# A chain of layers with a GRU: the first 256 tokens of layer 0 in two halves, and the GRU six slots earlier

**Profile.** The page is one execution under the profiler, slowest core; times in us unless marked ns, Lnnn a source line. Parts: engine busy times, 40 slices in busy tenths (PEclk is TensorE's granted clock), DMA queues, the critical chain, the costliest instruction groups (busy, mean ns, idle before and its releaser), DMA issues.

```text
span 569.2 us, 25245 instructions
## 1 busy us (share of the span) xinstructions
PE 548.2 (96%) x11090; PEld 410.3 (72%) x11090; DVE 342.0 (60%) x1178; ACT 270.1 (47%) x939; POOL 55.6 (10%) x79
## 2 busy tenths in 40 slices
PE   8989899999999999999999999999899999999997
PEld 8877666676677666665666666666698898898996
DVE  2784656865454556565665672696894754756414
ACT  2354565555655456564665666667523323311110
POOL 4220011000000000000000000000402402313310
PEclk9999999999999999999999999999999999999999
DMA  9498000002003223032230204325002003012000
GB/s 251 84 307 283 4 5 5 5 5 78 3 5 97 42 78 59 4 96 41 79 59 4 78 5 151 91 63 180 10 12 102 8 4 112 8 26 95 6 1 9
DMA packets 56070, 36.33 MB, mean 64 GB/s; under 512 B 30696, under 2 KB 49688, under 8 KB 55448
## 3 DMA queue, kind: packets, MB, share of 16 engines
q1 hardware_dynamic: 53552, 33.94, 21.1%
q10 hardware_dynamic: 2408, 0.78, 0.7%
HBM read 34.06 MB, written 0.64 MB: 61 GB/s over the span
## 4 chain that ended last, share of the span: by engine, by line
PE 74%; DVE 13%; DMA 4%; ACT 4%; issue 3%; SPq 1%; POOL 1%; DVEq 0%; POOLq 0%
PE U L1566 30%; PE Y L1566 30%; PE HH L1566 6%; PE ZR L1566 4%; PE M L1566 3%; DVE acc_a L955 2%; DMA l_bc<-dw 2%; DMA l_bc<-dmix 1%; DVE rh L955 1%; DMA dmix<-mix_turned 1%; DVE x L947 1%; DVE cmp_a L947 1%; SPq L546 1%; ACT cand_keep L774 1%; DVE cmp_b L947 1%
## 5 line engine op out<-in xcount | busy, mean ns | idle before, releaser
L1566 PE MATMUL U<-l_x,l_up 128*32 128x256 f32 x2048 | 136.9, 380 | 1.6 <-ACT gated L796 1.6
L796 ACT ACTIVATE gated<-U,b1T 128x256 f32<-128x256 f32 x256 | 106.5, 472 | 0.0
L1566 PEld LDWEIGHTS U<-l_x,l_up 128*32 128x32 f32 x2048 | 60.9, 111 | 20.4 <-ACT gated L796 2.1
L778 ACT ACTIVATE h<-ZR,rnn_b 128x8 f32<-128x8 f32 x128 | 34.2, 267 | 75.7 <-PE ZR L1566 75.7
L1566 PE MATMUL Y<-gated,l_dn 128*32 128x256 f32 x1024 | 68.6, 380 | 0.5 <-DVE product L947 0.5
L1041 DVE TENSOR_TENSOR_SCAN h_gru<-blend,cand_keep 128x32 f32<-128x32 f32 x128 | 28.7, 224 | 62.1 <-ACT cand_keep L774 60.7
L774 ACT ACTIVATE cand_keep<-HH 128x16 f32<-128x16 f32 x128 | 23.9, 187 | 88.4 <-PE HH L1566 88.2
L1566 PEld LDWEIGHTS HH<-rh,gru_u 128*32 128x32 f32 x1024 | 26.5, 108 | 47.3 <-DVE rh L955 41.2
L1566 PE MATMUL U<-scaled_hi,l_up_hi 128*128 128x256 f32 x192 | 57.3, 299 | 0.0
L1566 PE MATMUL U<-scaled_hi,l_up_lo 128*128 128x256 f32 x192 | 54.3, 283 | 0.0
L1566 PE MATMUL U<-scaled_lo,l_up_hi 128*128 128x256 f32 x192 | 54.1, 282 | 0.0
(11 more groups left out here) (275 smaller groups left out, 1083.7 us busy)
## 6 DMA issues: line engine op xcount, KB each, us to landing
l_bc<-dw SPq DMA_DIRECT2D x4, 1536.0 KB, 7.1
stage<-L_ffn_W_dram SPq DMA_DIRECT2D x48, 64.0 KB, 2.3
w_raw<-L_ffn_W_dram SPq DMA_DIRECT2D x12, 256.0 KB, 3.2
l_bc<-dmix SPq DMA_DIRECT2D x9, 256.0 KB, 3.9
l_bc<-dmix SPq DMA_DIRECT2D x3, 768.0 KB, 7.0
l_up<-L_ffn_W_dram SPq DMA_DIRECT2D x1, 2048.0 KB, 9.1
l_up<-L_ffn_w_dram SPq DMA_DIRECT2D x1, 2048.0 KB, 13.9
l_weighted<-dmix SPq DMA_DIRECT2D x3, 512.0 KB, 5.6
```

Source lines behind the costliest of these rows:

```text
L778: nc.scalar.activation(h3[:, at((step + 1) * B, B)], ZR[:, at(step % CT * B, B)], ACT.Tanh, bias=rnn_b[:, 0:1]).then_inc(rnn_h, 1)
L796: last = nc.scalar.activation(gated[:, n % 4, h * N:(h + 1) * N], U[n % 2][:, h * N:(h + 1) * N], ACT.Gelu, bias=b1T[:, col:col + 1])
L1566: return nc.tensor.matmul(out, lhsT, rhs, start=start, stop=stop, skip_group_check=shared)
```

**Old kernel.**

| | before |
|---|---|
| time, median of 3 runs | 571.64 us (571.62 to 571.8) |
| profiled execution | 570.99 us, span 569.2 us |
| TensorE busy | 548.2 us, 96% of the span |
| VectorE, ScalarE busy | 342.0 us (60%), 270.1 us (47%) |
| granted TensorE clock | 1.0 throughout (the full of the two levels, 2.4 GHz) |
| first gates of the GRU on TensorE | at 54.4 us |
| first unit of layer 1 on TensorE | at 120.6 us |
| TensorE's waits for `rh` in the first 140 us | 6.0 us in 14 waits, the longest 0.7 us |

**Computes.**

```python
# layer 0, conditioning: a shared SwiGLU and 2 of 8 experts
shared = silu(xf @ w1) * (xf @ w3) @ w2
s = sigmoid(concat([xf, tf], -1) @ router_W)
...
h = gelu(einsum('nc,ech->enh', xf, W1e)); y = einsum('enh,ehc->enc', h, W2e)
c = (shared + einsum('ne,enc->nc', combine, y)) / 3
# layer 0, ffn: 2 of 8 experts, widths 128 and 256
probs = sigmoid(c @ router_w.T)
...
h = square(relu(einsum('td,edw->tew', c, W1e)))
x = x + einsum('ted,te->td', einsum('tew,ewd->ted', h, W2e), combine)
# layer 1, conditioning: a GRU over the 128 tokens, 8 sequences at once
z = sigmoid(xzt + h @ U_z + vz); r = sigmoid(xrt + h @ U_r + vr)
hh = tanh(xht + r * h @ U + vh); h = (1 - z) * h + z * hh
# layers 1 and 2: top-2 experts of 8 over the GRU's output, then over layer 2's input
# layer 3: h = tanh(x_t @ Wx + b + h @ Wh), then a mixture of 12 experts
```

**Patch.** Chunk 0 of layer 0 is worked as two halves of 128 tokens. A unit c or f of a half takes four groups of 128 hidden features over 128 columns, where C and F take two groups over 256; so a half has three units c and three units f, and the slots of layer 0 stay 48. The order becomes c, c, C0 of chunk 1, f, f, and then the rest of chunk 1's C. The GRU's inputs of chunk 0 come in two halves, at steps 0 and 16. `GRU_SLOT` becomes 14, a step takes 3.75 quarters, and its candidate comes two quarters after its gates (before: 3 and one). The router's products of layer 0 and the Sigmoid behind them move from behind unit 1 to behind unit 0, and the weights of layer 0 have two semaphores in place of one.

```diff
-L0_UNITS = [("C", i, 0) for i in range(6)]
-for k in range(1, CHUNKS):
+HALF = CT // 2
+
+
+def halves(stream, t):
+
+    return [(stream, pair, t) for pair in range(3)]
+
+
+L0_UNITS = halves("c", 0) + halves("c", 1) + [("C", 0, 1)] + halves("f", 0) + halves("f", 1)
+L0_UNITS += [("C", i, 1) for i in range(1, 6)]
+for k in range(2, CHUNKS):
     for u in L0_LATE if k == CHUNKS - 1 else L0_EARLY:
         L0_UNITS += [(u[0], int(u[1]), k if u[0] == "C" else k - 1)]
...
-GRU_SLOT = L0_UNITS.index(("F", 5, 0)) + 5
+GRU_SLOT = L0_UNITS.index(("f", 2, 0)) + 5
...
+GATES = {step * 4 * (A_START - GRU_SLOT) // CT: step for step in range(CT)}
+
+
 def beat(n, quarter):
 
+    if not GRU_SLOT <= n < A_START:
+        return None, None
     g = 4 * (n - GRU_SLOT) + quarter
-    if not GRU_SLOT <= n < A_START or g // 3 >= CT or g % 3 == 2:
-        return None, None
-    return (g // 3, None) if g % 3 == 0 else (None, g // 3)
+    return GATES.get(g), GATES.get(g - 2)
 
...
-                    if quarter == 3 and n == 1:
+                    if quarter == 3 and n == 0:
                         sigmoid_c()
...
+            def add_half(j, t, experts, part, acc, comb, first=False):
+
+                if part >= len(experts):
+                    return
+                if part == 0:
+                    dve.wait_ge(y_full, j + 1)
+                src, weight = Y[j % 2][:, at(part * D, D)], comb[:, at(t * E + experts[part], 1)]
+                if first and part == 0:
+                    ins = ts(acc[:, t, :], src, weight, ALU.mult)
+                else:
+                    ins = stt(acc[:, t, :], src, weight, acc[:, t, :], ALU.mult, ALU.add)
+                if part == len(experts) - 1:
+                    ins.then_inc(y_free, 1)
+                    dve.wait_ge(y_free, j + 1)
+                else:
+                    own(ins)
...
             def finish(n):
 
                 stream, i, k = unit(n)
-                if (stream, i) == ("C", 0):
-                    dve.wait_ge(e_full, k + 1)
-                    stt(silu[:, :], act[:, :], 1.0, U[n % 2][:, :], ALU.add, ALU.mult).then_inc(silu_done, 1)
+                done = gated_by_silu(unit(n))
+                if (stream, i) in (("C", 0), ("c", 0)):
+                    cols = slice(0, N if stream == "c" else 512)
+                    dve.wait_ge(e_full, done)
+                    stt(silu[:, cols], act[:, cols], 1.0, U[n % 2][:, cols], ALU.add, ALU.mult).then_inc(silu_done, 1)
+                if (stream, i) == ("c", 0):
+                    dve.wait_ge(silu_done, done)
+                    stt(gated[:, n % 4, 0:N], silu[:, 0:N], 0.5, U[n % 2][:, N:], ALU.mult, ALU.mult).then_inc(gd_full, 1)
...
                     stt(gated[:, n % 4, :], silu[:, :], 0.5, U[n % 2][:, :], ALU.mult, ALU.mult).then_inc(gd_full, 1)
 
             def add_l0(n, part):
 
                 stream, i, k = unit(n)
-                if not stream or stream not in "CF" or n not in DOWNS:
+                if not stream or stream not in "CFcf" or n not in DOWNS:
                     return
                 j = DOWNS.index(n)
+                if (stream, i) == ("c", 0):
+                    if part == 0:
+                        dve.wait_ge(y_full, j + 1)
+                        v.tensor_copy(acc_a[:, k, :], Y[j % 2][:, 0:D]).then_inc(y_free, 1)
+                        dve.wait_ge(y_free, j + 1)
+                    return
+                if stream == "c":
+                    add_half(j, k, [4 * (i - 1) + e for e in range(4)], part, acc_a, comb_x)
+                    return
+                if stream == "f":
+                    add_half(j, k, [range(4), (4, 5), (6, 7)][i], part, acc_b, comb_f[0], i == 0)
+                    return
...
                 stream, i, k = unit(n - 4)
-                if (stream, i, k) == ("C", 5, 0):
+                half = at(k * P, P)
+                if (stream, i, k) == ("c", 2, 1):
                     dve.wait_ge(m_free, m_of("mid", 2) + 1)
-                if (stream, i, k) == ("C", 5, 1):
+                if (stream, i, k) == ("f", 2, 0):
                     dve.wait_ge(m_free, m_of("mid", 3) + 1)
+                if (stream, i) == ("c", 2):
+                    ts(c0[0][:, half], taken("c_half", k)[:, 0:P], 1.0 / 3.0, ALU.mult).then_inc(m_free, 1)
+                if (stream, i) == ("f", 2):
...
                         finish(n - 1)
-                        if n == 2:
+                        if n == 1:
                             scores_c()
                             route_c(range(TILES), (0,))
-                            add_l0(1, 0)
+                            add_l0(0, 0)
                             route_c(range(TILES), (3, 4, 5))
                     route_f_quarter(n, quarter)
                     if quarter == 2:
                         take_sums(n)
-                    if n != 4:
+                    if n != 3:
                         add_l0(n - 3, quarter)
...
-            def gru_inputs(chunk):
-
-                for g, bank in ((0, ZR[:, 0:N]), (1, HH[:, 0:N]), (2, HH[:, N:2 * N])):
-                    tmm(bank, pair_w[:, g * D:(g + 1) * D].bitcast(F32), sel_pair[:, :].bitcast(F32), g != 2, False, True)
-                    tmm(bank, gru_w[:, g, :], x1[:, at(chunk * N, N)], False, False, True)
+            def gru_inputs(chunk, first, columns, start):
+
+                for g, bank in ((0, ZR[:, at(first, columns)]), (1, HH[:, at(first, columns)]), (2, HH[:, at(N + first, columns)])):
+                    tmm(bank, pair_w[:, g * D:(g + 1) * D].bitcast(F32), sel_pair[:, 0:columns].bitcast(F32), start and g != 2, False, True)
+                    tmm(bank, gru_w[:, g, :], x1[:, at(chunk * N + first, columns)], False, False, True)
 
             def gru_gates_of(step):
                 if step == 0:
                     pe.wait_ge(gru_scaled, 1)
+                    pe.wait_ge(pair_ready, 1)
                 else:
                     pe.wait_ge(gru_h, step)
-                if step == 0:
-                    pe.wait_ge(pair_ready, 1)
-                if step % CT == 0:
+                if step < CT and step % HALF == 0:
+                    pe.wait_ge(m_free, m_of("f_half", step // HALF) + 1)
+                    gru_inputs(0, step * B, P, step == 0)
+                elif step % CT == 0:
                     pe.wait_ge(m_free, m_of("f", step // CT) + 1)
-                    gru_inputs(step // CT)
+                    gru_inputs(step // CT, 0, N, True)
                 h = h_states[:, at((step - 1) % CT * B, B)]
                 for g in (1, 0):
...
                     elif stream == "F":
                         last = tmm(u, l0f_up[:, at((2 * i + h) * P, P)], c0[k % 2][:, :])
+                    elif stream in "cf":
+                        for j in (2 * h, 2 * h + 1):
+                            if stream == "f":
+                                w = l0f_up[:, at((4 * i + j) * P, P)]
+                            else:
+                                w = l0_up[:, 4 * (i - 1) + j, :] if i else l0_w13[:, h, at(j % 2 * P, P)]
+                            last = tmm(U[n % 2][:, at(j * P, P)], w, (xT if stream == "c" else c0[0])[:, at(k * P, P)])
...
             def project_waits(n):
                 stream, i, k = unit(n)
-                if n in (0, 1):
-                    pe.wait_ge(ld_w13[n], 16)
                 if n == 0:
+                    for loaded in ld_w13:
+                        pe.wait_ge(loaded, 16)
                     pe.wait_ge(x_first, 1)
-                if n == 2:
-                    pe.wait_ge(ld_l0, 16 * L0_LOADS)
-                if (stream, i, k) == ("F", 0, 0):
+                if n == 1:
+                    pe.wait_ge(ld_l0_up, 16)
+                if (stream, i, k) == ("f", 0, 0):
                     pe.wait_ge(ld_l0f, 16 * L0F_LOADS)
+                if (stream, i) == ("f", 0):
+                    pe.wait_ge(m_free, m_of("c_half", k) + 1)
                 if (stream, i) == ("F", 0):
                     pe.wait_ge(m_free, m_of("c", k) + 1)
...
                 j = DOWNS.index(n)
                 if j == 0 and 0 in halves:
                     pe.wait_ge(x_rest, 2)
+                    pe.wait_ge(ld_l0, 16 * L0_LOADS)
                 if 0 in halves:
                     wait_hidden(n)
                     if j >= 2:
                         pe.wait_ge(y_free, j - 1)
                 y = Y[j % 2]
+                if stream in "cf":
+                    for part in halves:
+                        for q in (2 * part, 2 * part + 1):
+                            hid = gated[:, n % 4, at(q * P, P)]
+                            if (stream, i) == ("c", 0):
+                                if part == 0:
+                                    last = tmm(y[:, 0:D], hid, l0_w2[:, q, :], q == 0, q == 1)
+                            elif stream == "c":
+                                last = tmm(y[:, at(q * D, D)], hid, l0_dn[:, 4 * (i - 1) + q, :])
+                            elif i == 0:
```

(120 more changed lines are left out.)

1 line of the change is left out of this document (added).

**Predicted.** The tensor engine was taken as the bound, with only its idle time changing: 571.6 - 4.9 (GRU waits) + 0.6 (column parts) + 1.2 (start) = 568.5 us. The forecast was 568.4 us, range 565.8 to 571.2.

**After the run.** New time over old: 1.0107, so slower.

| | before | after |
|---|---|---|
| time, median of 4 runs each | 571.63 us (571.34 to 571.8) | 577.07 us (576.22 to 580.15) |
| ratio after / before, 95% interval | | 1.0107 [1.0081, 1.0133] |
| profiled execution, its span | 570.99 us, 569.2 us | 576.22 us, 573.3 us |
| step 32 of the GRU, the first behind slot 44 (its `reset`) | 120.55 us | 121.86 us |
| step 127 of the GRU, its last | 329.00 us | 333.38 us |

What follows compares the result with a forecast made beforehand.

Steps and rivals of the forecast that it cites:

- TensorE's total of products hardly changes: Whole kernel: same units, 128 GRU steps and set-up, so only the tensor engine's idle time before layer 1's first unit counts.
- Everything behind the first unit of layer 1 moves along: After layer 1's first unit: all later work should shift by the same time as that unit; no separate size given.
- I leave 2 us idle: GRU steps in the first 140 us: 2 us of 6.9 us idle stays, from late scans behind single quarters.
- The chain to `rh` is covered: Between a GRU step's gates and candidate: two quarters, some 1.1 us, should cover the 0.81 us chain through ScalarE and VectorE.
- the sum had 4.9: GRU waits in the first 140 us: a gain of 4.9 us, from 6.9 us idle down to 2 us.
- Six more slots in column parts cost 0.6 us: Six added slots: 24 down products in 32-column parts at 0.29 us instead of 0.27, costing 0.6 us.
- Halving the units costs nothing, the start costs 1.2 us: Layer 0's chunk 0: half-width products take 0.27 us against 0.53; waits for x copies, first Gelu and second half's gating add 1.2 us.
- The rival that the prediction named: GRU steps: ScalarE and VectorE working other units in order keep the 6.9 us gap, giving 573.4 us; any slowdown had chance 0.09.

**Why the prediction was wrong.**

The kernel took 577.07 us instead of 568.4, 1.07% more than before [0.81%, 1.33%].

**The main cause, missing from the sum.** The prediction said that TensorE's total of products hardly changes, so that only its idle time counts, and it summed as idle time waits for other engines and nothing else. That step failed: the delivery of TensorE's own program stood at nothing. It has to arrive too, in packets of 256 instructions over the DMA engines. The change moves the GRU and the products in four column parts, the part of the kernel richest in instructions, from 54 us to 41 us, into the 8 MB of weights of layers 1 and 2 that keep the DMA engines full (share 1.03 to 1.05) until about 56 us. TensorE stopped for 3.40 us from 50.6 us, in the middle of a product, with one instruction packet among 506 of weights; this stop and 14 smaller ones in the traces of its variants each end 1.3 to 1.7 us behind the end of an instruction packet. With TensorE's program kept and layer 2's weights loaded later in 16 pieces, the stop is gone and the ratio to before falls from 1.0107 to 0.9987 [0.9964, 1.001], about 1.2% or 6.9 us (within some 2 us, by the two intervals); the same pieces give the kernel before nothing (1.0002 [0.9977, 1.0028]). With the loads kept and fewer instructions there (whole products up to slot 20) the stop is gone too, 573.33 us; with more of them (column parts from slot 12) there are two stops and 577.73 us.

The 6.9 us are more than the 3.4 of the stop. Part may be the clock: the profiled execution of after had a mean granted clock of 1.0 and took 576.22 us, its other three runs had 0.996 to 0.997, and in the kernel with two stops the clock stood at 0.51, the lower level, for 3 us behind the first. A mean of 0.996 to 0.997 over some 575 us is a loss of about 2 us, an estimate that takes TensorE as the limit throughout. How much of the difference it is was not separated.

**"Everything behind the first unit of layer 1 moves along" failed.** From step 32 to step 127 of the GRU 3.07 us more were lost (1.31 us late at the first, 4.38 at the last), over the same instructions. Of the four stores of routing weights behind which time is lost, three now have an instruction packet 2.1 to 2.5 us behind their start, where it fell 0.1 to 0.3 us behind it, and the load that follows such a store begins 4.5 us after it in place of 3.5. VectorE waits for that load in order (1.47 us at 255.97 for 0.31 before), and the candidate's `rh` waits behind it (1.70 us for 0.54). Three longer waits of this kind make up 2.35 of the 3.07 us. With column parts from slot 12, which make the program 182 instructions longer ahead of it so that the packets come earlier, this loss is 0.65 us, and with the loads in pieces as well it is 0.76 us, for 2.9 with the pieces alone. That the packet's place moves the store's landing rests on these traces, and the load's own time, 3.9 to 5.5 us, matters beside it; by what path a packet delays a store was not shown.

**"I leave 2 us idle" was mis-sized.** The chain to `rh` is covered as argued: 5.6 us in 13 waits up to slot 44 became 0.8 in two. But the scan's `h_gru` was then late in 14 waits, 4.4 us. Together that is 5.1 us; the gain was 0.5 us, where the sum had 4.9 (over the first 140 us, a little past slot 44). The forecast had the single quarter behind the candidate in one step of four: six of the 14 waits fall on these steps, 2.1 us, about what it left idle. The other eight, 2.3 us, fall on steps with two quarters behind the candidate, where VectorE's other sums and ScalarE's table load come into the same chain; these it did not have. The timeline of after (idle before, in brackets) shows the latter:

```profile
65.83 1.28 ACT L841 ACT_TABLE_LOAD   x1
...
67.43 0.22 DVE L1069 TENSOR_TENSOR_SCAN h_gru<-blend,cand_keep 128x32 f32<-128x32 f32 x1 [1.04 <-ACT cand_keep L793]
...
67.71 0.25 PE L1636 MATMUL HH<-h_gru,gru_u 128*32 128x8 f32 x8 [0.23 <-DVE h_gru L1069]
```

**"Six more slots in column parts cost 0.6 us" had the wrong sign.** With whole products in those slots and the loads as they were, the first eight GRU steps took 19.25 us, 18.42 of them busy; with column parts and layer 2's loads later they took 16.67 us, 15.47 busy, and in the change itself TensorE is busy for 16.28 us in them. So the parts saved TensorE some 2 us of work there; only their instructions were dear.

**"Halving the units costs nothing, the start costs 1.2 us" was near.** The products over 128 columns take 0.26 to 0.28 us (4.2 us for 32 records and 6.7 us for 48, two a product), as forecast, and the waits at the start are 2.9 us in the traces that begin like before's, 2.1 before: 0.9 us more. The largest is not the one named, though; it is the second half's input to layer 0's ffn, in the timeline of after:

```profile
32.20 1.16 PE L1636 MATMUL U<-l_in,l0f_up 128*128 128x128 f32 x8 [1.52 <-DVE l_in L979]
```

**The account.** 3.4 (stop) + 0.9 (start) - 0.5 (GRU's waits) + 3.1 (behind slot 44) = 6.9 us up to the last GRU step. The profiled execution of after is 4.4 us late there, but it happened to begin early: its router products start at 9.64 us, those of four of its five variants at 12.0 to 12.6 (the fifth's at 10.3), so some 2.4 us have to be added, 6.8 in all. The timed medians differ by 5.4 us and the two spans by 4.1. From the last GRU step to the end the traces differ by up to 3.3 us among themselves, which is not explained. That the sum equals the 6.9 us that the later loads gave back is chance: with the later loads the cost of the start and 2.9 us behind slot 44 stay. The rival that the prediction named, the `rh` waits staying and 573.4 us, didn't happen as such, though its mechanism, VectorE and ScalarE at other units' work, shows in the waits for the scan; the time went over its 573.4 us by ways that were not on the list. Whether the change can pay once its losses are taken away stays open: with the loads in pieces and the column parts from slot 12, which removes the long stop and most of the loss behind slot 44, 2.4 us of smaller stops for instructions came up elsewhere, and the kernel took 571.96 us (ratio 1.0018 [0.9989, 1.0048]).

**What to carry to other kernels.**

Before a dense stretch of small instructions is moved forward, look at what the DMA engines do there: count TensorE's instructions per microsecond, divide by the instructions in a packet, and see whether each packet finds room beside the bulk loads. Loads that aren't needed soon can wait or go in pieces. An "issue" wait in the middle of one product, with no semaphore there and an instruction packet just ahead of its end, is the sign of it. And when the quarters of a recurrent step are dealt out anew, sum the waits of both halves of its chain: covering one uncovers the other.

**What was not expected of the hardware.**

- Instructions and data share the DMA engines visibly: 6.9 us between two packets of 256 TensorE instructions under loads of 290 to 380 GB/s (44.3 to 51.2 us), 3.5 to 3.8 us in the same stretch of the same program with the loads out of the way.
- One packet of 16 KB changes when a store of four pieces of 2 KB is followed by its load: 2.74 to 2.97 us with none near or one 0.6 to 0.9 us ahead, 3.1 to 4.2 with one about at its start, 3.6 to 4.7 with one 1.0 to 2.5 us behind it (62 of 64 stores in eight traces). Inserting 182 instructions far ahead shifted this for the rest of the GRU.
- With column parts from slot 12, a wait of 0.75 us for the scan and a stop of 1.18 us right behind it were followed by 3 us at half clock (0.51); the single stop of 3.40 us in the profiled execution of after was not (1.00 before, in and behind it).
